# Order of the weight splits in a two-product transformer block, with other instruction orders in its first two and last two steps

### What does this kernel compute?

```python
def ref(x):                                   # x: [32, 512, 256]
    a = layernorm(x)                          # no gain
    x = x + encoder(a)
    n = layernorm(x)
    return x + ffn(n)

def encoder(src):                             # 16 heads of 16
    q, k, v = split(src @ in_proj_w.T + in_proj_b)
    p = softmax(q @ k.T / 4, axis=-2)         # per head, over the 512 queries
    post = gelu(p @ v) / sqrt(512)
    y = LN(src + post @ out_w.T + out_b) * ln1_g + ln1_b
    f = gelu(y @ lin1_w.T + lin1_b) @ lin2_w.T + lin2_b
    return LN(y + f) * ln2_g + ln2_b

def ffn(n):                                   # router over 8, top 2, weights sum
    w = sum(normalized top-2 router probabilities)
    return (gelu_tanh(n @ w1 + b1) @ w2 + b2) * w
```

### Which lines change?

1. VectorE takes the statistics of the first norm first, and then splits Wqk, Wv and Wo, each behind the load of its own. Wr and the bias rows are split at the end of body(-1). TensorE, ScalarE and GpSimd no longer wait for the whole setup.
2. In body(-1), q and k of the second half go into `hs` and not into `aT`, so ScalarE's waits for the scratch writes are gone there; both loads of k for element 0 are issued ahead of the second half's scratch writes; element 1's statistics come right behind the second q/k tile.
3. The late weights are loaded in another order, partly during body(0). GpSimd splits piece 0 in body(-1), pieces 1 to 5 in steps of half a subtraction, one per group from group 2 of element 0 on, and pieces 6 and 7 at the end of body(0). `project_shift` (16 matmuls of one column) moves from body(-1) to group 4 of element 0.
4. In body(1), VectorE does the attention split, norm 1 and y1 first, and the second and third norm of element 0 behind them; GpSimd's part of norm 2 moves to the end of body(1), that of norm 3 into body(2).
5. In body(32), the norm transposes, lin2, the router and ffn1(0), ffn1(1) alternate, and VectorE takes its ffn2 splits earlier; in body(32) and body(33) the second transpose writes PV and not QL, and does not wait for the first one's low part.

Cut to its core (left out: where rows and scratch tiles lie, semaphore declarations, single waits, and the order of VectorE's splits in body(32)):

```diff
--- before.py
+++ after.py
...
@@ -219,8 +222,11 @@
...
-        def qkhl(job, part):
-
+        def qkhl(i, job, part):
+            if isinstance(i, int) and i == -1 and job >= 2:
+                return hs[:, job - 2, part, :]
             return aT[:, part, job % 2, :]
...
@@ -238,6 +244,10 @@
...
             return hs[:, k % 2, part, :] if k % 4 < 2 else nT[:, part, k % 2, :]
+        def n_bank(i, pr):
+            return PV if isinstance(i, int) and i >= B and pr == 1 else QL
...
@@ -331,10 +341,13 @@
...
             sp.dma_start(xin[:], x[0].rearrange("(c p) d -> p c d", p=P)).then_inc(s_x, 16)
-            for raw, _w, src in early:
-                sp.dma_start(raw, src.rearrange("p a b -> p (a b)")).then_inc(s_w, 16)
-            sp.dma_start(bqk_c[:], bqk).then_inc(s_w, 16)
-            sp.dma_start(ident[:], ident_in).then_inc(s_w, 16)
+            for n in range(3):
+                raw, _w, src = early[n]
+                sp.dma_start(raw, src.rearrange("p a b -> p (a b)")).then_inc(s_we[n], 16)
+                if n == 0:
+                    sp.dma_start(ident[:], ident_in).then_inc(s_c0, 16)
+                    sp.dma_start(bqk_c[:], bqk).then_inc(s_c0, 16)
+            sp.dma_start(early[3][0], wr.rearrange("p a b -> p (a b)")).then_inc(s_w, 16)
             sp.dma_start(masks[:], masks_in).then_inc(s_w, 16)
...
@@ -343,12 +356,12 @@
...
             sp.dma_start(gains[:], gb.unsqueeze(0).to_broadcast([P, 5, D])).then_inc(s_w, 16)
-            for n in (0, 3, 4, 5, 6, 7, 1, 2):
+            def load_late(n):
                 raw, _w, src, at = late[n]
-                if n == 1:
-
-                    sp.wait_ge(s_wlo, NW)
                 sp.dma_start(raw, src[:, at, :].rearrange("p a b -> p (a b)")).then_inc(s_wl[n], 16)
+            load_late(0)
...
@@ -403,14 +416,24 @@
...
                     keep_k(0)
+                if isinstance(i, int) and i == 0:
+                    load_late(4)
+                    load_late(5)
                 if cur:
...
                     load_q(0)
+                    if not cur:
+                        load_k(0, 0, 0)
+                        load_k(0, 0, 1)
                     keep_q(1)
                     keep_k(1)
-                    load_k(i + 1, 0, 0)
+                    if cur:
+                        load_k(i + 1, 0, 0)
+                if isinstance(i, int) and i == 0:
+                    load_late(6)
+                    load_late(7)
                 if prv:
...
@@ -419,8 +442,14 @@
...
                 if nxt:
-                    load_k(i + 1, 0, 1)
+                    if cur:
+                        load_k(i + 1, 0, 1)
                     load_q(1)
+                if isinstance(i, int) and i == -1:
+                    sp.wait_ge(s_wlo, 3)
+                    for n in (2, 3, 1):
+                        load_late(n)
                 if old:
...
@@ -568,13 +598,14 @@
...
                     if pr == 1:
-                        pe.wait_ge(s_ntlo, 2 * o + 1)
+                        if n_bank(i, 1) is QL:
+                            pe.wait_ge(s_ntlo, 2 * o + 1)
                     elif nxt:
...
                         pe.wait_ge(s_rc, 10 * (o - 1) + 1)
-                    transposes(QL, xr[:, 2 * pr:2 * pr + 2, :]).then_inc(s_nt, 1)
+                    transposes(n_bank(i, pr), xr[:, 2 * pr:2 * pr + 2, :]).then_inc(s_nt, 1)
...
@@ -599,14 +630,30 @@
...
-                if isinstance(i, int) and i == 1:
-                    pe.wait_ge(s_llo, NL)
+                def project_shift():
+                    pe.wait_ge(s_w, 16 * N_LOADS)
+                    for n in range(2):
+                        pe.wait_ge(s_wl[2 + n], 16)
+                    for k in range(FT):
+                        for kt in range(KT):
+                            mm = pe.matmul(BL[0][:, k:k + 1], (y1, x1)[kt][:].rearrange("p c d -> p (c d)")[:, k * P:(k + 1) * P],
+                                           ln1_c[:, 1, kt:kt + 1], start=(kt == 0), stop=(kt == KT - 1))
+                    mm.then_inc(s_bp, 1)
                 if cur:
...
                         scores(t)
-                for kind, n in FIRST:
-                    other(kind, n)
-                for gr in range(G):
+                if isinstance(i, int) and i == 1:
+                    pe.wait_ge(s_llo, NL)
+                    pe.wait_ge(s_rows, 2)
+                    pe.wait_ge(s_wlo, NW)
+                if nxt or cur:
+                    for kind, n in FIRST:
+                        other(kind, n)
+                for gr in range(G) if nxt or cur else ():
+                    if gr == 4 and isinstance(i, int) and i == 0:
+                        project_shift()
                     for j in range(4):
...
@@ -687,9 +726,26 @@
...
+                if not cur and not nxt:
+                    n_transposes(0)
+                    if prv:
+                        lin2(0)
+                        lin2(1)
+                    n_transposes(1)
+                    if prv:
+                        lin2(2)
+                        lin2(3)
+                    router()
                 if old:
                     ffn1(0)
+                    if prv and not cur:
+                        for n in range(4, 10):
+                            lin2(n)
                     ffn1(1)
+                    if prv and not cur:
+                        for n in range(10, 16):
+                            lin2(n)
                 if cur:
...
@@ -746,14 +801,14 @@
...
                     act.wait_ge(s_qk, 4 * (i + 1) + job + 1)
-                    if job == 2:
+                    if job == 2 and cur:
                         act.wait_ge(s_qscr[0], 32 * (i + 2))
                         carrier(act)
-                    if job == 3:
+                    if job == 3 and cur:
                         act.wait_ge(s_kscr[0], 48 * (i + 2))
...
                     tile = (0, 2, 1, 3)[job]
-                    act.activation(qkhl(job, 0), qk_bank(i, job)[:], ACT.Identity, bias=bqk_c[:, tile:tile + 1]).then_inc(s_qkhi, 1)
+                    act.activation(qkhl(i, job, 0), qk_bank(i, job)[:], ACT.Identity, bias=bqk_c[:, tile:tile + 1]).then_inc(s_qkhi, 1)
...
@@ -880,42 +935,12 @@
...
-            act.wait_ge(s_const, 1)
             for n in range(2):
...
         def _(dve):
-
-            dve.memset(rows_raw, 0.0).then_inc(s_zero, 1)
-            dve.memset(vpad[:], 0.0).then_inc(s_zero, 1)
-            dve.wait_ge(s_zero, 2)
-            dve.wait_ge(s_w, 16 * N_LOADS)
-            for n in range(2):
-                dve.tensor_scalar(sel[:, n, :], ident[:], 0.0, masks[:, n + 1:n + 2], ALU.mult, ALU.add)
...
-            for raw, w, _src in early:
-                dve.tensor_copy(part_of(w, 0), raw).then_inc(s_whi, 1)
-            for k, (raw, w, _src) in enumerate(early):
-                dve.wait_ge(s_whi, k + 1)
-                dve.tensor_tensor(part_of(w, 1), raw, part_of(w, 0).bitcast(F32), ALU.subtract).then_inc(s_wlo, 1)
...
@@ -948,8 +973,43 @@
...
+            def split_early(n):
+                raw, w, _src = early[n]
+                dve.tensor_copy(part_of(w, 0), raw).then_inc(s_whi, 1)
+                dve.wait_ge(s_whi, n + 1)
+                dve.tensor_tensor(part_of(w, 1), raw, part_of(w, 0).bitcast(F32), ALU.subtract).then_inc(s_wlo, 1)
+            def split_rows():
+                dve.wait_ge(s_w, 16 * N_LOADS)
+                split_early(3)
+                for n in range(2):
+                    dve.tensor_scalar(sel[:, n, :], ident[:], 0.0, masks[:, n + 1:n + 2], ALU.mult, ALU.add)
+                dve.tensor_tensor(rows_raw[0:2, :], rows_raw[0:2, :], shift_raw, ALU.add).then_inc(s_scaled, 1)
+                dve.wait_ge(s_scaled, 4)
+                dve.tensor_copy(rows_hi, rows_raw).then_inc(s_rows, 1)
+                dve.wait_ge(s_rows, 1)
+                dve.scalar_tensor_tensor(rows_s[:], rows_hi.bitcast(F32), masks[:, 0:1], rows_raw, ALU.mult,
+                                         ALU.add).then_inc(s_rows, 1)
             stats0(0, 0)
             stats0(0, 1)
+            dve.wait_ge(s_we[0], 16)
...
+            split_early(0)
+            dve.wait_ge(s_we[1], 16)
+            split_early(1)
+            dve.wait_ge(s_we[2], 16)
+            dve.tensor_scalar(early[2][0], early[2][0], 1.0 / math.sqrt(S), None, ALU.mult).then_inc(s_scaled, 1)
+            dve.wait_ge(s_scaled, 3)
+            split_early(2)
             for n in range(2):
...
@@ -1030,17 +1094,17 @@
...
                             qk_lo(n // 2)
+                        if kind == "Q" and n == 3 and not cur and nxt:
+                            stats0(1, 0)
+                            stats0(1, 1)
+                        if kind == "F" and n == 8 and isinstance(i, int) and i == 0:
+                            add_shift()
                         if kind == "N" and old:
...
                     scale_last()
-
-                def add_shift():
-                    if isinstance(i, int) and i == -1:
```

(154 more changed lines are left out.)

29 lines of the change are left out of this document (6 added, 23 removed).

### What did one profiled run look like?

The page is one execution under the profiler, slowest core; times in us unless marked ns, Lnnn a source line. Parts: engine busy times, 40 slices in busy tenths (PEclk is TensorE's granted clock), DMA queues, the critical chain, the costliest instruction groups (busy, mean ns, idle before and its releaser), DMA issues.

```text
span 3251.9 us, 69824 instructions
## 1 busy us (share of the span) xinstructions
PE 3153.7 (97%) x19616; PEld 2290.7 (70%) x19616; DVE 2420.2 (74%) x4979; ACT 2284.1 (70%) x5442; POOL 2002.9 (62%) x2619
## 2 busy tenths in 40 slices
PE   5889999999999999999999999999999999999998
PEld 3556677776677776677776677776777776777777
DVE  4668777778777778777778777787777787777773
ACT  3667776667776667776678776678776678776773
POOL 4666666656666666666666666666666666666553
PEclk8889999999999999999999999999999999999999
DMA  6333433233422333322333332333332333332210
GB/s 187 76 91 91 105 84 73 80 86 90 103 77 72 80 93 90 103 78 64 84 97 90 95 85 62 86 95 93 91 85 66 83 94 97 88 85 63 75 27 20
DMA packets 171255, 275.20 MB, mean 85 GB/s; under 512 B 13878, under 2 KB 63164, under 8 KB 171196
## 3 DMA queue, kind: packets, MB, share of 16 engines
q1 hardware_dynamic: 171196, 274.48, 32.5%
HBM read 173.76 MB, written 100.66 MB: 84 GB/s over the span
## 4 chain that ended last, share of the span: by engine, by line
PE 87%; issue 2%; DVE 2%; ACT 1%; POOL 0%; DVEq 0%; ACTq 0%; POOLq 0%
PE bl L478 21%; PE score L467 17%; PE score L513 15%; PE pv L529 14%; PE ql L467 8%; PE ql L457 4%; PE pv L467 3%; PE ql L586 2%; PE pv L457 1%; PE ql L449 1%; PE bl L442 1%; DVE negmax L973 1%; PE bl L449 1%; DVE aT L963 1%; ACT aT L756 1%
## 5 line engine op out<-in xcount | busy, mean ns | idle before, releaser
L973 DVE TENSOR_REDUCE negmax<-score 128x1 f32<-128x512 f32 x2048 | 1319.6, 686 | 344.4 <-PE score L513 338.2
L793 ACT ACTIVATE E<-score,negmax 128x512 f32<-128x512 f32 x2048 | 1385.1, 689 | 112.7 <-DVE negmax L973 101.5
L513 PE MATMUL score<-qst,kst 128*128 128x512 f32 x2048 | 781.2, 431 | 19.4 <-ACT E L793 11.1
L1281 POOL TENSOR_TENSOR rZ<-Z,minus_c 128x4 f32<-128x4 f32 x480 | 485.3, 1011 | 502.5 <-ACT E L793 502.3
L513 PEld LDWEIGHTS score<-qst,kst 128*128 128x128 f32 x2048 | 362.7, 189 | 468.4 <-ACT E L793 438.0
L529 PE MATMUL pv<-E,vpad 128*32 128x512 f32 x4096 | 549.7, 609 | 10.8 <-POOL vpad L1288 6.6
L478 PEld LDWEIGHTS bl<-W,hs 128*128 128x128 f32 x3072 | 435.4, 189 | 39.6 <-POOL hs L1262 6.1
L478 PE MATMUL bl<-W,hs 128*128 128x256 f32 x3072 | 450.2, 282 | 5.0 <-POOL hs L1262 5.0
L793 ACT ACTIVATION_READ_ACCUMULATOR E<-score,negmax 128x1 f32 x2048 | 419.1, 205 | 0.0
L467 PE MATMUL score<-xT,F 128*128 128x512 f32 x1536 | 377.1, 401 | 0.0
L467 PEld LDWEIGHTS score<-xT,F 128*128 128x128 f32 x1536 | 285.4, 189 | 115.3 <-issue 50.3
(11 more groups left out here) (140 smaller groups left out, 4518.7 us busy)
## 6 DMA issues: line engine op xcount, KB each, us to landing
qst<-q_scratch SPq DMA_DIRECT2D x256, 256.0 KB, 6.2
kst<-k_scratch SPq DMA_DIRECT2D x256, 256.0 KB, 4.1
k_scratch<-aT SPq DMA_DIRECT2D x192, 256.0 KB
q_scratch<-aT SPq DMA_DIRECT2D x128, 256.0 KB
xin<-in_x SPq DMA_DIRECT2D x32, 512.0 KB, 3.5
xr<-in_x SPq DMA_DIRECT2D x32, 512.0 KB, 3.5
out<-x SPq DMA_DIRECT2D x64, 256.0 KB, 2.2
g<-in_f SPq DMA_DIRECT2D x4, 512.0 KB, 7.0
```

The costliest lines, as they stand in the source:

```text
L513: pe.matmul(SB[j][:], kst[:, par, j, sc * P:(sc + 1) * P], qst[:, 4 * half + j, :], start=True, stop=True).then_inc(s_score, 1)
L793: act.activation(E[:, t % ES, :], SB[t % 4][:], ACT.Exp, bias=negmax[:, t:t + 1], accum_out=Z[:, t // 4, t % 4:t % 4 + 1]).then_inc(s_exp, 1)
L973: dve.tensor_reduce(negmax[:, t:t + 1], SB[t % 4][:], AX.X, ALU.max, negate=True).then_inc(s_max, 1)
L1281: pool.tensor_tensor(rZ[:, gr % 2, :], Z[:, gr, :], minus_c[:], ALU.pow).then_inc(s_rz, 1)
```

### What were the times without the change?

| what | value |
|---|---|
| median of 3 runs | 3255.9 us (3255.81 to 3256.03) |
| profiled execution | 3253.73 us, span 3251.9 us |
| mean granted clock of TensorE | 0.988 |
| TensorE busy | 3153.7 us, 97% of the span |
| VectorE / ScalarE / GpSimd busy | 74% / 70% / 62% |
| chain that ended last | TensorE 87%, issue 2%, VectorE 2%, ScalarE 1% |

### Faster or slower?

Faster: a run takes 0.86% less time than it did.

The changed kernel takes 3227.47 us (median of 4 runs, 3225.78 to 3228.31); the kernel before, on the same chip, 3255.86 us (3253.35 to 3256.03). The ratio is 0.9914, with a 95% interval of 0.9897 to 0.9931. The profiled execution has a span of 3226.1 us; that of before had 3251.9.

The account below looks back on a forecast made before the run. TensorE, 97% busy, was taken to bound the kernel between its ends. Start 18, shift -4, vpad 3, element 1 6, norms -2 and the end 3 + 3 sum to 27 us less, 3229 us, between 3219 and 3241.

Parts of the forecast that it names:

- The claim that carried it: Whole kernel: TensorE bounds the unchanged steady part; all gain lies in idle time of body(-1) to body(1) and the last two bodies.
- Projections 12 us earlier, with the norm done 10 to 11 us into the kernel: Start: statistics behind the load of x alone begin near 5 us, so projections begin at 14, 12 us earlier.
- 6 us less from the projections to the first scores, by ScalarE's dropped waits and earlier loads of k: Start: 29.7 us of scratch traffic before the scores shrinks by 6 without ScalarE's waits and with k loaded earlier.
- The 16 one-column matmuls of the projected shift, moved into element 0, cost 4 us: Element 0: the shift's matmuls, earlier off the main path, now stand amid the scores and cost about 4 us.
- 3 us back from TensorE's waits for vpad: Element 0: halved split steps take back about 3 of the 6.4 us for which TensorE waited for vpad.
- Element 1: 6 us from VectorE doing the attention split first, 2 given back by the postponed norms: Element 1: out projection wait shrinks to element 0's 3.3 us, 6 less; postponed norms give back about 2.
- The end, 3 us in body(32) and 3 in body(33): Last two bodies: ffn1 fills 3 of 5.0 us waiting for lin2 splits; unblocked second transpose, shorter gap and clock give 3.
- the clock that may stay up: End: with the shorter gap TensorE's clock may stay up, part of 3 us taken together with the second transpose.
- The way to the other side that was named: Elements 0 to 2: later splits and postponed norm 3 delay vpad, clock falls, over 27 us lost, near 3264; slower 0.01.

### Why was the prediction right, and which terms missed?

The kernel took 3227.5 us where 3229 was forecast, inside the range of 3219 to 3241. The claim that carried it holds: the steady middle is bound by TensorE and was left alone, and the gain, 3255.9 to 3227.5 us, comes in the main from idle time of TensorE at the two ends: of the 25.8 us between the two traces 20.8 are less idle time, and 5.0 are less busy time for the same number of matmuls, at a mean granted clock of 0.990 for 0.988, which the forecast did not count apart. The main cause, 10.7 us and the largest single part, is that VectorE no longer does the whole weight setup ahead of the first norm's statistics. These begin at 4.39 us and not at 16.48, the first projections at 15.71 and not at 26.40. With that order alone put back, the projections began at 26.16 us, the first scores 10.9 us later than in the changed kernel, and the kernel took 3238.4 us, 0.9957 of the time of before on the same chip, where the changed kernel took 0.9914.

Point by point:

- **Projections 12 us earlier, with the norm done 10 to 11 us into the kernel.** 10.7 measured, and the norm was done at 13.1. The statistics did begin 12.1 us earlier, but the way from them to the first transposes takes 7.8 us and not 5.5: GpSimd's norm now runs beside VectorE's splits. With the setup first again it took 5.5. ScalarE's table load, now at the very start, gave 0.9 back.
- **6 us less from the projections to the first scores, by ScalarE's dropped waits and earlier loads of k.** 6.7 measured, so the size was near, but half of the reason was wrong, and that the size held is luck. With only the loads of k put back behind the second half's scratch writes, the way was 6.0 us longer, of which 4.3 were left at element 2's out projection; with only ScalarE's waits put back, the first scores stayed (38.55 and 38.64 us). The first scores need q and k of the first half and nothing that ScalarE's waits held; the loads of k stood behind those waits only through the order of the transfers.
- **The 16 one-column matmuls of the projected shift, moved into element 0, cost 4 us.** Wrong: with 14 of them left out the stretch from the first scores to element 0's out projection took 67.5 us, with all of them 66.4, and 65.5 to 68.1 in four other kernels with the same stretch. They take 3.5 us on TensorE while ScalarE waits 5.5 us for the scratch write of q, until 61 us with and without them. Behind that step the trace without them had the lower clock for longer (0.50 against 1.00 from 64 to 68 us), so a saving of under about 1 us can't be excluded.
- **3 us back from TensorE's waits for vpad (v scaled by GpSimd), by splitting the late weights in smaller steps.** Those fell from 6.4 to 0.8 us, but the stretch from the first scores to the out projection became only 1.1 us shorter, less than its spread of 65.5 to 68.1 us. Two costs that the forecast lacks stand against them: that of the next point, and ScalarE's wait of 5.5 us for the scratch write of q, which is new. Before, that step began 17.3 us behind the first scores, after a wait of 0.5 us for TensorE; now it begins at 22.5. Three late weight pieces of 512 KB, issued from 44.91 to 45.86 us, and the next x now stand directly ahead of that write, issued at 46.88. That they delay it is argued from this order; no run moved them. What the smaller steps are worth alone wasn't measured either.
- **Not foreseen: a cost of 2.8 us in element 0.** In the kernel before, GpSimd's eight pieces stood in every second of the 16 groups and were done by then. Now the groups hold only pieces 1 to 4, pieces 5 and 6 stand behind the last group, and they run beside VectorE's attention split. VectorE's 128x512 subtraction took 1.63 us and not 0.69, its cast 1.26 and not 0.42, and the out projection waited 6.01 us and not 3.25. With GpSimd held back until the split was done, all three were as before, and the first scores to the out projection took 64.1 us, where six traces with GpSimd's splits in place had 65.5 to 68.1. That shows the cost of the wait; a gain in the whole time was not clear of the spread (ratio 0.9907 against 0.9914). The Trainium skill (GPSIMD Engine Reference, section Specifications) says that GpSimd shares its SBUF interfaces with VectorE, in contention with VectorE instructions that have two SBUF inputs or run in a 2-port mode; the trace agrees with 1.63 against 0.69 us for the subtraction, whose two inputs lie in SBUF.
- **Element 1: 6 us from VectorE doing the attention split first, 2 given back by the postponed norms.** The wait of the out projection fell from 9.73 to 3.69 us and the way from one out projection to the next by 5.2; with the old order put back it grew by 5.8. Nothing was given back: from element 1 to element 2 it took 99.90 us before and 99.88 after. VectorE has some 13 us there between its last y1 part and the first maximum, and the postponed norms fit in.
- **The end, 3 us in body(32) and 3 in body(33).** 2.15 and 1.38 measured, by the two traces alone; no run took this part apart, so what made these gains is not shown. In body(32) lin2's waits fell by 3.4 us and the router's by 0.4, but 0.9 at the first transpose and 0.8 at ffn2 are new. In body(33) the waits of the transposes and the router fell from 3.55 to 2.22 us. The step that failed here is the clock that may stay up: it fell to 0.50 from 3196 to 3200 us, as it had from 3221 to 3225, and the router with ffn1 takes 16.5 us as before (3.58 + 12.91, before 2.65 + 13.88).

So the sum of 27 us met 28.4 by the medians (25.8 by the two traces) partly by luck, because misses cancel: 4 us charged for the shift and 2 for the norms were not paid, the projections and the end gave less than forecast, and the contention and ScalarE's new wait were not in the sum. The way to the other side that was named, GpSimd's later splits holding back vpad while TensorE's clock falls, did not come: the waits for vpad were 0.8 us. Its 3264 us had no working.

The windows of the changed kernel around that last gap (stretch, length, busy time of TensorE, its weight loads, VectorE, ScalarE and GpSimd, granted clock, DMA share, GB/s):

```profile
3188.00:3192.00 4.00, 3.23 (x28) 2.99 (x27) 1.45 (x4) 1.06 (x2) 1.09 (x2) 1.00 0.00 0
3192.00:3196.00 4.00, 2.54 (x12) 2.54 (x13) 1.40 (x3) 1.31 (x2) 1.21 (x2) 0.66 0.40 131
3196.00:3200.00 4.00, 4.00 (x12) 3.35 (x13) 1.99 (x13) 1.67 (x3) 0.00 (x0) 0.50 0.01 4
3200.00:3204.00 4.00, 4.00 (x18) 3.23 (x17) 0.00 (x0) 1.90 (x3) 0.00 (x0) 0.99 0.00 0
```

The clock is at its lower level, 0.50 or 1.2 GHz, from 3196 to 3200 us, behind a wait of 2.2 us, and the engine is busy the whole time there: shortening the gap from 3.55 us, in two waits, did not keep the upper level. The kernel before has the same stretch 25 us later:

```profile
3217.00:3221.00 4.00, 2.22 (x16) 2.02 (x17) 0.91 (x2) 1.88 (x2) 1.21 (x2) 0.93 0.34 112
3221.00:3225.00 4.00, 4.00 (x12) 3.37 (x13) 1.99 (x13) 1.66 (x3) 0.00 (x0) 0.50 0.02 4
```

### What carries over to other kernels?

In a kernel whose middle is bound by one engine, look at that engine's idle time at the two ends, and ask of each item ahead of the first useful instruction who needs it and when: 10.5 us hung on statistics that stood behind weights they did not need. Before charging a moved piece of work its length, look at what the other engines wait for in the same stretch; 3.5 us of matmuls beside a 5.5 us transfer wait cost nothing that could be told from the spread. And before filling GpSimd's free time with large SBUF operations, look at what VectorE does at that moment: here its attention split, which TensorE waited for, became 2.8 us longer.

### What did the runs show of the hardware?

VectorE and GpSimd slowed each other in several places where both worked on SBUF tiles. On VectorE, a 128x512 subtraction of two SBUF tiles went from 0.69 to 1.63 us and a 128x512 cast from 0.42 to 1.26; on GpSimd, a 128x1024 `TENSOR_SCALAR` from 1.05 to 1.48. In the changed kernel VectorE's 128x512 addition with one input in PSUM kept 0.69 us beside a GpSimd addition:

```profile
106.04 2.51 POOL L1432 TENSOR_TENSOR v<-g,gains 128x512 f32<-128x512 f32 x2
...
107.97 0.69 DVE L1143 TENSOR_TENSOR y<-ql,ares 128x512 f32<-128x512 f32 x1 [3.02 <-PE ql L483]
```

Even GpSimd's two tiny powers (128x2) of the first norm show it, beside VectorE's splits: 3.10 us for both, against 1.41 before. VectorE's 128x512 subtraction for Wv, from 9.18 us, ran beside them and kept its 0.69.
